# A graph layer on one core: ten edge tiles in the last group in place of fourteen

### Which function is being tuned?

```python
h = relu(layernorm(x))
rel = concatenate([h[src], h[dst], edge_attr])              # 200000 x 384
rel_effects = relu(rel @ re_w1 + re_b1) @ re_w2 + re_b2     # 200000 x 128
agg = segment_sum(rel_effects, dst, 12500)
out = x + relu(concatenate([h, agg]) @ ea_w1 + ea_b1) @ ea_w2 + ea_b2
```

### Which lines change?

Only 1088 edges of the last group are new. It now has 10 tiles (5 pairs): those 1088 edges and 192 masked copies. Its loads, its gathers and all engines' pair steps are cut to that; the loops over steps keep their length, so that the node work behind them stays in the same steps. With another tile count the last row of `local_row` has another order, so ACT writes it by itself in the first stage (`last_row`), and it is stored by a transfer of its own. On PE, the last pair's sums now come ahead of the transposes of the two end blocks, not behind them.

```diff
     OVER = NG * GE - E
     WIN = L
     PAIRS = TG // 2
-    NU = NG * PAIRS
+    REAL = E - (NG - 1) * GE
+    TL = 2 * (-(-REAL // (2 * L)))
+    GL = TL * L
+    NU = (NG - 1) * PAIRS + TL // 2
     AW = HID + 2
     DUMMY = NPAD
     NE = -(-E // L)
@@ -201,6 +204,7 @@
         recv = spread.bitcast(i32)
         h_quad = of_stage1[:, 0:2 * QUAD * D].rearrange("p (b t d) -> p b t d", b=2, t=QUAD)
         row = sb("row", [L, 2, GE], bf16)
+        last_row = row[:, 1, 0:GL]
         col = sb("col", [L, 2, TG])
         idx = sb("idx", [L, 4, TG], i32)
         hTw = sb("hTw", [L, 2, L])
@@ -422,22 +426,26 @@
                 def store_locals():
                     sp.wait_ge(s.tail_masked, 1)
                     sp.dma_start(local_dram, local[0:NG, :]).then_inc(s.local_st, 16)
-                    sp.wait_ge(s.row_ok, 2)
-                    sp.dma_start(local_row_dram, local_row[0:NG, :]).then_inc(s.local_st, 16)
-
-                def edge_slice(g, size):
+                    sp.wait_ge(s.row_ok, 3)
+                    sp.dma_start(local_row_dram[0:NG - 1, :], local_row[0:NG - 1, :]).then_inc(s.local_st, 16)
+                    sp.dma_start(local_row_dram[NG - 1:NG, 0:GL], last_row[NG - 1:NG, :]).then_inc(s.local_st, 16)
+
+                def tiles_of(g):
+
+                    return TL if g.turn is None and g.k == NG - 1 else TG
+
+                def edge_slice(g):
 
                     if g.turn is None:
-                        e0 = TAIL0 if g.k == NG - 1 else g.k * GE
-                        return slice(e0, e0 + size)
+                        return slice(E - GL, E) if g.k == NG - 1 else slice(g.k * GE, (g.k + 1) * GE)
                     assert g.last < NG - 1
-                    return bass.ds(g.i * GE, size)
+                    return bass.ds(g.i * GE, GE)
 
                 def load_idx(g):
                     if g.least(4):
                         sp.wait_ge(s.pre_ok, PAIRS * (g.i - 3))
                         apart(sp)
-                    sp.dma_start(idx[:, g.k % 4, :], src[edge_slice(g, GE)].rearrange("(p t) -> p t", t=TG)).then_inc(idx_sem[g.k % 4], 16)
+                    sp.dma_start(idx[:, g.k % 4, 0:tiles_of(g)], src[edge_slice(g)].rearrange("(p t) -> p t", t=tiles_of(g))).then_inc(idx_sem[g.k % 4], 16)
 
                 load_idx(Step(0))
                 load_idx(Step(1))
@@ -473,15 +481,15 @@
                     if g.least(2):
                         sp.wait_ge(s.dist_ok, PAIRS * (g.i - 1))
                         apart(sp)
-                    sp.dma_start(row[:, b, :], local_row_dram[bass.ds(g.i, 1), :].rearrange("o e -> (o e)").partition_broadcast(L)).then_inc(row_sem[b], 16)
+                    sp.dma_start(row[:, b, 0:tiles_of(g) * L], local_row_dram[bass.ds(g.i, 1), 0:tiles_of(g) * L].rearrange("o e -> (o e)").partition_broadcast(L)).then_inc(row_sem[b], 16)
                     if g.least(2):
                         sp.wait_ge(s.eT_ps, PAIRS * (g.i - 1))
                         apart(sp)
-                    sp.dma_start(e_in[:, b, :, :], edge_attr[edge_slice(g, GE), :].rearrange("(p t) d -> p t d", t=TG)).then_inc(e_sem[b], 16)
+                    sp.dma_start(e_in[:, b, 0:tiles_of(g), :], edge_attr[edge_slice(g), :].rearrange("(p t) d -> p t d", t=tiles_of(g))).then_inc(e_sem[b], 16)
                     if g.least(2):
                         sp.wait_ge(s.oh_ok, PAIRS * (g.i - 1))
                         apart(sp)
-                    sp.dma_start(col[:, b, :], local_dram[bass.ds(g.i, 1), :].rearrange("o (p t) -> (o p) t", t=TG)).then_inc(col_sem[b], 16)
+                    sp.dma_start(col[:, b, 0:tiles_of(g)], local_dram[bass.ds(g.i, 1), GE - tiles_of(g) * L:GE].rearrange("o (p t) -> (o p) t", t=tiles_of(g))).then_inc(col_sem[b], 16)
 
                 def zero_tile(t):
                     sp.dma_start(sums_dram[t.span(L), :], zeros[:, :]).then_inc(zero_sem[t.k % 4], 16)
@@ -554,7 +562,7 @@
                         store_out(t.back(1))
 
                 def windowed():
-                    sp.wait_ge(s.local_st, 32)
+                    sp.wait_ge(s.local_st, 48)
                     sp.wait_ge(s.hT_ok, NQ)
                     sp.wait_ge(s.zeroed, 1)
                     sp.wait_ge(s.begins_in, 32)
...
@@ -661,7 +669,7 @@
                         apart(pool)
                         if from_x(g):
                             return
-                        for u in range(PAIRS):
+                        for u in range(TL // 2 if g.turn is None and g.k == NG - 1 else PAIRS):
                             if g.least(2):
                                 pool.wait_ge(s.pre_ok, PAIRS * (g.i - 2) + u + 1)
                                 apart(pool)
@@ -749,6 +757,10 @@
                         q0 = (NG - 1) // 32 * 32
                         nc.scalar.activation(local[q0:NG, 0:OVER], local[q0:NG, 0:OVER], ACT.Identity, bias=fill_col[q0:NG, 0:1],
                                              scale=keep_col[q0:NG, 0:1]).then_inc(s.tail_masked, 1)
+                    if q == 9:
+                        act.wait_ge(s.tail_masked, 1)
+                        nc.scalar.copy(last_row[q0:NG, :].rearrange("g (t p) -> g p t", p=L),
+                                       local[q0:NG, GE - GL:GE].rearrange("g (p t) -> g p t", t=TL)).then_inc(s.row_ok, 1)
                     if q == 8:
                         act.wait_ge(s.b1_in, 32)
                         act.wait_ge(s.c2_in, 32)
@@ -851,10 +863,10 @@
                                          bias=c1[:, 0:1]).then_inc(s.end_U_act, 1)
 
                 def windowed():
-                    act.wait_ge(s.local_st, 32)
+                    act.wait_ge(s.local_st, 48)
                     take_distance(Step(0))
                     q_hi(Step(0))
-                    run(act, NU + 2, edge_step, UNROLL, EDGE_LOOPS)
+                    run(act, NG * PAIRS + 2, edge_step, UNROLL, EDGE_LOOPS)
                     finish_end()
 
                 def general():
@@ -1020,7 +1032,7 @@
 
                 def add_window(w):
 
-                    dve.wait_ge(s.sums_ps, PAIRS * (w.i + 1))
+                    dve.wait_ge(s.sums_ps, NU if w.turn is None and w.k == NG - 1 else PAIRS * (w.i + 1))
                     dve.wait_ge(s.win_in, 16 * (w.i + 1))
                     if w.least(2):
                         dve.wait_ge(s.win_st, 16 * (w.i - 1))
...
@@ -1330,7 +1342,7 @@
                         for t in range(2):
                             o = sums_bank[g.k % 2][:, 0:AW]
                             nc.tensor.matmul(o, oh[:, b, t, :], hhi[:, b, t, :], start=(at == 0 and t == 0), stop=False)
-                            mm = nc.tensor.matmul(o, oh[:, b, t, :], hlo[:, b, t, :], start=False, stop=(at == PAIRS - 1 and t == 1))
+                            mm = nc.tensor.matmul(o, oh[:, b, t, :], hlo[:, b, t, :], start=False, stop=(t == 1 and (at == PAIRS - 1 or w.turn is None and w.k == NU - 1)))
                         mm.then_inc(s.sums_ps, 1)
 
                 def end_transpose(i, S):
@@ -1367,12 +1379,11 @@
                     pe.wait_ge(s.x_fill, 1)
                     make_Q(Step(0))
                     transpose_features(Step(0))
-                    run(pe, NU + 2, edge_step, UNROLL, EDGE_LOOPS)
+                    run(pe, NG * PAIRS + 2, edge_step, UNROLL, EDGE_LOOPS)
                     pe.wait_ge(s.oh_ok, NU - 1)
                     pe.wait_ge(s.end_S_in, 32)
                     for i in range(2):
                         end_transpose(i, end_S[:, i, :])
-                    edge_step(Step(NU + 2))
                     pe.wait_ge(s.o_ok, NTN)
                     pe.wait_ge(s.oh_ok, NU)
                     pe.wait_ge(s.end_const_in, 16 * (ENDS + 1))
```

More of the change, by code:

```diff
@@ L655, in windowed @@
                         pool.wait_ge(P_st[b], 16 * ((NQ + 3 - b) // 4))
-                    pool.wait_ge(s.local_st, 32)
+                    pool.wait_ge(s.local_st, 48)
                     def gather(g):
@@ L1130, in windowed @@
                     q_lo(Step(0))
-                    run(dve, NU + 2, edge_step, UNROLL, EDGE_LOOPS)
+                    run(dve, NG * PAIRS + 2, edge_step, UNROLL, EDGE_LOOPS)
                     finish_end()
```

### Where does the old version spend its time?

How to read it: one execution, slowest core, us unless ns; L and a number is a source line. 1 busy time by engine, 2 the same in 40 slices (tenths; PEclk the granted TensorE clock), 3 DMA queues, 4 the chain that set the end, 5 groups by cost and what they waited for, 6 DMA issues and landing times.

```text
span 1987.4 us, 58480 instructions
## 1 busy us (share of the span) xinstructions
PE 1911.9 (96%) x15358; PEld 1852.2 (93%) x15358; DVE 1756.0 (88%) x4096; ACT 1521.5 (77%) x3781; POOL 1489.3 (75%) x1588
## 2 busy tenths in 40 slices
PE   5689998899999999999999999999999999999999
PEld 4589998899999999999999999999999999999999
DVE  8669988879998989789999997999999989999988
ACT  5568876678887877778888877888888768888776
POOL 7777777777777777777777777777777777777775
PEclk9999999999999999999999999999999999999999
DMA  9977776667777777777777777777777767777775
GB/s 280 289 234 225 229 229 201 213 206 239 237 236 228 233 234 229 217 228 238 234 234 233 233 233 223 235 233 233 233 235 235 233 202 236 239 234 239 238 232 152
DMA packets 274683, 458.38 MB, mean 231 GB/s; under 512 B 74741, under 2 KB 196514, under 8 KB 274578
## 3 DMA queue, kind: packets, MB, share of 16 engines
q1 hardware_dynamic: 199562, 255.95, 41.1%
q0 software_dynamic: 74144, 201.03, 34.7%
q10 hardware_dynamic: 872, 0.17, 0.1%
HBM read 398.94 MB, written 50.70 MB: 226 GB/s over the span
## 4 chain that ended last, share of the span: by engine, by line
PE 69%; DMA 10%; DVE 8%; issue 5%; POOL 4%; SPq 2%; ACT 1%; DVEq 0%; POOLq 0%; ACTq 0%
PE bank L1299 8%; PE bank L1332 7%; PE bank L1302 7%; PE bank L1300 7%; PE bank L1303 7%; PE bank L1301 7%; PE bank L1333 7%; PE bank L1276 6%; DMA e_in<-in_edge_attr 6%; POOL area L669 4%; PE bank L1231 2%; PE bank L1260 2%; PE bank L1264 2%; PE bank L1259 2%; PE bank L1247 2%
## 5 line engine op out<-in xcount | busy, mean ns | idle before, releaser
L669 POOL DMA_INDIRECT area<-P_dram,idx x1498 | 1417.4, 946 | 458.4 <-issue 403.5
L822 ACT ACTIVATE hhi<-bank 128x512 fp32r<-128x512 f32 x784 | 473.4, 604 | 292.3 <-DVE bank L1056 180.8
L1056 DVE TENSOR_TENSOR bank<-bank,area 128x512 f32<-128x512 f32 x749 | 518.5, 692 | 34.7 <-DMA area<-P_dram,idx 16.8
L1087 DVE SCALAR_TENSOR_TENSOR hlo<-bank,hhi 128x512 fp32r<-128x512 f32 x784 | 537.6, 686 | 11.2 <-ACT hhi L822 0.9
L1299 PE MATMUL bank<-whi,ehi 128*128 128x256 f32 x1568 | 512.2, 327 | 8.6 <-DVE hlo L1087 8.5
L1067 DVE TENSOR_TENSOR elo<-bank,ehi 128x256 fp32r<-128x256 f32 x784 | 329.5, 420 | 145.1 <-ACT ehi L816 127.6
L1332 PE MATMUL bank<-hhi,oh 128*128 128x258 f32 x1568 | 450.2, 308 | 0.3 <-DVE hlo L1087 0.3
L1302 PE MATMUL bank<-Qhi,ohT 128*128 128x256 f32 x1568 | 443.1, 283 | 0.0
L1303 PE MATMUL bank<-Qlo,ohT 128*128 128x256 f32 x1568 | 442.7, 282 | 0.0
L1300 PE MATMUL bank<-wlo,ehi 128*128 128x256 f32 x1568 | 442.4, 282 | 0.0
L1301 PE MATMUL bank<-whi,elo 128*128 128x256 f32 x1568 | 442.2, 282 | 0.0
(11 more groups left out here) (127 smaller groups left out, 2425.6 us busy)
## 6 DMA issues: line engine op xcount, KB each, us to landing
e_in<-in_edge_attr SPq DMA_DIRECT2D x112, 896.0 KB
row<-local_row_dram SPq DMA_DIRECT2D x112, 448.0 KB, 5.1
area<-P_dram,idx POOLq DMA_INDIRECT x1498
sums_dram<-zeros SPq DMA_DIRECT2D x116, 129.0 KB
win<-sums_dram SPq DMA_DIRECT2D x112, 129.0 KB
sums_dram<-win_out SPq DMA_DIRECT2D x111, 129.0 KB
P_dram<-area SPq DMA_DIRECT2D x25, 512.0 KB, 5.0
S_in<-sums_dram SPq DMA_DIRECT2D x95, 129.0 KB
```

The lines of the kernel that those rows point to most:

```text
L669: nc.gpsimd.indirect_dma_start(out=P_in[:, b, t, :], out_offset=None, in_=P_dram[:, :], in_offset=bass.IndirectOffsetOnAxis(ap=idx[:, g.k ...
L822: nc.scalar.activation(hhi[:, v.k % 2, :, 0:HID], pre[v.k % 2], ACT.Relu).then_inc(s.hi_ok, 1)
L1056: nc.vector.tensor_tensor(pre[b], pre[b], P_in[:, g.k % 2, 2 * at:2 * at + 2, :], ALU.add).then_inc(s.pre_ok, 1)
L1087: nc.vector.scalar_tensor_tensor(hlo[:, b, :, 0:HID], pre[b], 0.0, hhi[:, b, :, 0:HID].bitcast(f32), ALU.max, ALU.subtract).then_inc(s.lo_ ...
```

### What were the times without the change?

| | before |
|---|---|
| median of 3 runs | 1991.97 us (1990.85 to 1992.31) |
| the profiled execution | 1989.2 us |
| its span in the trace | 1987.4 us |
| PE matmul busy | 1911.9 us (96%) |
| DVE busy | 1756.0 us (88%) |
| ACT busy | 1521.5 us (77%) |
| POOL busy | 1489.3 us (75%) |
| PE in the chain that ended last | 69% of the span |

### What did the forecast say?

TensorE was taken to bound the last stretch, with a second chain through VectorE, store and fetch limiting the gain. Of 4.1 us removed, 1.2 to 1.7 return; 1.5 us off 1991.97 gives 1990.4 us, range 1988.6 to 1992.0.

### Did it help?

About level: a run takes 0.23% more time than it did.

| | before | after |
|---|---|---|
| median, runs taken side by side | 1993.43 us (22 runs) | 1997.83 us (22 runs) |
| ratio, 95% interval | | 1.0023 [1.0015, 1.0031] |
| the profiled execution | 1989.2 us | 1995.53 us |
| its span in the trace | 1987.4 us | 1993.8 us |
| PE matmul busy | 1911.9 us | 1912.3 us |

The kernel became slower by 0.23%, 4.4 us between the medians.

A forecast was written before the change was run, and what follows sets the result against it.

The forecast's parts named there:

- The gain at the end: End of the last stretch: removing two pairs, about 4.1 us of work, brings back only 1.2 to 1.7 us; 1.5 taken.
- the fetch: End: two blocks of sums, issued 1972.11 to 1972.93, land at about 1975.7 us; TensorE would wait, transposes 0.6 us earlier.
- The step that failed: First stage: the 10.50 us wait for node features should swallow the added ScalarE copy and store, about 1.5 us.
- The store: First stage: one small store added, given no time of its own, in front of the 10.50 us wait.
- The 1.5 us forecast for it: First stage: ScalarE copy of 1280 columns, priced by the 0.60 us that ScalarE takes for 512 columns.
- The strongest way to lose: First stage delayed by the extra copy and store's whole 2 us or more, nothing left at the end: 1993 us.

### Why was the prediction wrong?

The forecast was no measurable change, 1990.4 us from 1991.97, with a gain of about 1.5 us at the end and nothing lost in the first stage. Measured was a loss of 0.23% [0.15%, 0.31%], 1997.83 us beside 1993.43. Two small things that the change added to the first stage cost more than the four tiles saved in the last group gave back. The larger of the two, by the middle of intervals that overlap, is the store of 111 rows, +0.27% by itself; the other is the ScalarE copy, +0.15% by itself.

**The gain at the end was right in kind and a little small.** The prediction said that two pairs of about 2.05 us would not come back whole, since the transposes of the end blocks hang on the window of the group before the last, its store and a fetch. In the traces the end from that window on fell from 18.6 to 15.9 us, 2.7 us in place of 1.5. The mis-sized term is the fetch: it was taken to land at about 1975.7 us, 6.9 us after the window was added, so that TensorE would wait for it and the transposes come 0.6 us earlier. They came 2.3 us earlier, 5.2 us after the window in place of 7.5, directly behind the last pair's sums, and the fetch was not in the chain. (The end of those sums was forecast well, 5.2 us after the window.) The store in front of the fetch let it be issued 2.5 us after the window, not 3.3, and its slower load landed in 2.2 us, not 3.4. The DMA share is 0.17 from 1980 to 1990 us here, and was 0.33 from 1970 to 1980 us before; that the emptier engines made the store and the fetch faster was not tried by itself. With the short last group alone, without the copy and with one store of all rows, the kernel took 0.9985 [0.9976, 0.9994] of the time of before, about 3 us less.

**The step that failed is that a wait of 10.50 us for the node features would swallow the added copy and store.** That wait was read as slack. It was the opposite: before, the DMA engines are busy all the time there (a share of 0.99 to 1.05 from 48 to 70 us), and the load that ends the wait is issued by a queue that works in program order behind the stores of P = h @ w1a. What delayed a store of P, or held transfers up, delayed the loads behind it here. In the changed kernel the share fell to 0.37 from 48 to 54 us and to 0.74 from 62 to 70 us, and the first edge transposes started at 112.41 us instead of 104.13. Part of that is TensorE's clock, which no term of the forecast held: behind either stop it was granted 0.50 for 5 to 6 us, and eight matmuls of the chain took 3.78 and 2.84 us instead of 1.74.

**The store was not sized at all beyond "small".** To write the last row from another place, the change stores 111 rows and 1 row in place of 112. The kernel before with this split alone took 1.0027 [1.0016, 1.0037] times as long, 2001.46 us beside 1996.42. In its trace at most 5 of the 3.5 KB row packets run at once, over 9.3 us, where the 112 rows of before ran up to 15 at once in 3.6 us; stores of P behind it landed late, ACT waited 6.99 us for their buffers, and the next feature load was issued at 68.46 us, not 60.97. Stored as 96, 15 and 1 rows, and with no copy, the ten-tile kernel came to 0.9985 [0.9976, 0.9994] times before; stored as 111 and 1, to 1.0011 [1.0000, 1.0021]. So the count of rows decided, not the number of transfers nor the store of the single row. The Trainium skill, page "DMA: Bandwidth & Descriptors", section "Why a DMA increments its semaphore by 16 and not by 1", says that such a transfer is spread over the largest number of engines, up to 16, that divides the outermost dimension of both its source and its destination; by that rule 111 rows go over 3, 112 and 96 over 16, and 15 over 15. The packets agree in kind: 2.1 to 2.4 at once on average and 4 or 5 at most for 111 rows, 15 or 16 at most for 112. The records do not name the engine of a packet, and the most at once is above 3, so the number 3 itself is not shown.

**The copy was priced from the wrong row.** The 1.5 us forecast for it were worked out from ACT copies of 512 neighbouring columns in 0.60 us. This copy reorders 1280 places in runs of ten, and took 5.99 us. A better neighbour was in the chain: VectorE's two casts of `turn_rows`, which reorder 896 places each in the same manner, at 2.05 us apiece. That would have made about 2.9 us of 1280 places, still half of what ScalarE took. With the same places copied in runs of 128 the copy took 2.51 us. The kernel before with the copy added alone took 1.0015 [1.0004, 1.0026] times as long. While the copy held ScalarE, a store of P that ScalarE feeds, and the load behind it, were issued about 5 us late.

**The sum.** By the runs, +0.27% for the 111 rows, +0.15% for the copy and −0.15% for the four tiles make +0.27%, against +0.23% measured for all together; each part is uncertain by about 0.1%. The change without its copy, 111 rows and ten tiles, came to 1.0011 [1.0000, 1.0021], where the parts give 1.0012.

The strongest way to lose was named, the copy and the store delaying the first stage, but with 2 us and a chance of 0.05 for anything slower by over 0.2%; the traces show 8.3 us.

**What stays open.** With the copy alone the first transposes came 6.8 us later in the trace, but the time was only about 3 us longer, and the interval does not reach 6.8. Nor do the delays add up: 6.8 us with the copy alone and 5.6 us with the split store alone, but 8.3 us with both. From the first transposes to the window of the group before the last it was 1864.7 us before, 1865.1 with the copy alone, 1865.5 after the change, 1867.4 with the split store alone, 1867.8 with the short group alone, 1868.3 with the copy in the other order, 1870.1 without the copy and 1871.7 with 96 and 15 rows, one trace each. These differences of up to 7 us follow no change to that stage. They make the edges' stage of a single trace a poor witness for effects of a few microseconds; the ratios are the better one.

### What carries over to other kernels?

A wait for a load is not by itself room for more work: look first whether the DMA engines are idle in it, and what the queue that issues the load has to wait for. A price is taken from a row with the same access pattern, not just the same engine and size, and a transfer that is cut from 112 rows to 111 is another transfer. When a saving of a few tiles needs a special case, set the price of the special case, in the stage where it runs, against the saving.

### What did the runs show of the hardware?

- One store of 388.5 KB in 111 rows held up the transfers behind it: 8.3 to 9.3 us from its first packet to its last with at most 4 or 5 at once, against 2.4 to 3.6 us with 15 or 16 at once for 112 rows. With 96 and 15 rows it was 3.4 us, 15 at once.
- A load of node features behind the 111 rows took 14.0 to 14.9 us from its issue, 10.5 us before.
- TensorE's granted clock was 0.50 (1.2 GHz, the lower of two levels) from 50 to 55 us in the changed kernel, after 0.99 us of work in the 4 us from 46 to 50 us; eight matmuls took 3.78 us then, and 1.89 us at full clock.
- ScalarE needed 5.99 us for a cast of 16 partitions by 1280 places in runs of 10 that are written 256 bytes apart, and 2.51 us in runs of 128 written side by side. Which of the two, the short runs or the scattered writes, cost the difference was not tried.
